# Cross-attention with a routed expert layer: the vector engine's order within a tile's period, and scores of tile 3 among the value heads

### What does this kernel compute?

```python
x = x + tanh(g_xattn) * (softmax(q(ln(x)) @ k(ctx).T / 8) @ v(ctx)  @ Wo + bo)   # 8 heads of 64
router = softmax(ln(x) @ Wr)            # 8 experts, one chosen per token (argmax)
h = gelu(ln(x) @ W1[e] + b1[e])         # 512 wide, exact gelu
x = x + tanh(g_ffn) * max(router) * (h @ W2[e] + b2[e])
```

### What does the change do?

DVE's order in a period t of the loop is new. Before, the period began with rsum(t), and the reciprocals were followed by the residual of tile t - 2, the next maximum and the rest. Now rsum(t + 1) is taken in mid-period, directly behind head_max(t + 2) and x_logits(t + 2). Work on SBUF (gate, mark_expert, count_tokens, scale_logits, max_logit, subtract_max, normalise_x) stands ahead of the maximum; copy_xT, piece, mark_maxima and first_maximum stand behind the reciprocals. The marks of a group are so split over two periods. In the head of the program TensorE takes scores(3) between value heads 5 and 6, and transpose_probs(1) ahead of the first pieces; DVE takes statistics(2), rsum(1), head_max(3), normalise_x(2) and statistics(3) earlier; the loops of both engines begin at t = 1. POOL takes invert_std1(2) one tile earlier. No instruction is added or left out.

```diff
             for t in range(1, T):
                 normalise(t)
-                if t == 2:
+                if t == 1:
                     invert_std1(2, 2 * TB, T)
...
             transpose_probs(0)
-            for h in range(4, H):
+            for h in range(4, 6):
                 values_of_head(h)
+            scores(3)
+            for h in range(6, H):
+                values_of_head(h)
+            transpose_probs(1)
             turn_piece(0)
             turn_piece(1)
-
-            for t in range(T):
-                if 2 < t + 2 < T:
+            transpose_x(2)
+
+            for t in range(1, T):
+                if 3 < t + 2 < T:
                     scores(t + 2)
                 if t % 2 == 0 and t // 2 + 2 < NPAIR:
                     transpose_x(t // 2 + 2)
                 if (k := piece_in(t)) is not None:
                     turn_piece(k)
-                if t >= 1:
+                if t >= 2:
                     transpose_probs(t)
-                    attend(t - 1)
+                attend(t - 1)
...
             normalise_x(1)
+            statistics(2)
             head_max(0)
...
             x_logits(2)
-            for h in range(2, H):
+            invert_sums(1)
+            for h in range(2, 6):
                 empty_vwT(h)
+            head_max(3)
+            x_logits(3)
+            for h in range(6, H):
+                empty_vwT(h)
+            normalise_x(2)
+            statistics(3)
             piece(0)
             piece(1)
-            invert_sums(1)
-            normalise_x(2)
-
-            for t in range(T):
+            aggregate(2 * TB, T)
+            copy_xT(2)
+
+            for t in range(1, T):
                 if t >= 2:
-                    invert_sums(t)
                     residual(t - 2)
                     residual_stats(t - 2)
                 if (g := group_of(t - 4)) is not None:
                     own_rank(g)
-                    own_place(g)
                     sum_exps(g)
-                    invert_sum(g)
                 if t >= 2:
                     aggregate_x2(t - 2)
-                if t in (0, 1):
-                    statistics(2 + t)
-                if 2 < t + 2 < T:
+                if (g := group_of(t - 4)) is not None:
+                    own_place(g)
+                    invert_sum(g)
+                    gate(g)
+                if (g := group_of(t - 3)) is not None:
+                    mark_expert(g)
+                    count_tokens(g)
+                    scale_logits(g)
+                if (g := group_of(t - 2)) is not None:
+                    max_logit(g)
+                    subtract_max(g)
+                if t % 2 == 1 and (t + 1) // 2 + 2 < NPAIR:
+                    normalise_x((t + 1) // 2 + 2)
+                if 3 < t + 2 < T:
                     head_max(t + 2)
                     if t + 2 == 2 * TB:
                         deviations(2, 2 * TB, T)
                     x_logits(t + 2)
+                if 1 < t + 1 < T:
+                    invert_sums(t + 1)
                 if t % 2 == 0 and t // 2 + 2 < NPAIR:
                     copy_xT(t // 2 + 2)
                 if (k := piece_in(t)) is not None:
                     piece(k)
-                if t == 1:
-                    aggregate(2 * TB, T)
-                if (g := group_of(t - 4)) is not None:
-                    gate(g)
-                if (g := group_of(t - 3)) is not None:
-                    scale_logits(g)
                 if (g := group_of(t - 2)) is not None:
-                    max_logit(g)
-                    subtract_max(g)
                     mark_maxima(g)
                     first_maximum(g)
-                    mark_expert(g)
-                    count_tokens(g)
-                if t % 2 == 1 and (t + 1) // 2 + 2 < NPAIR:
-                    normalise_x((t + 1) // 2 + 2)
 
             g = len(GROUPS) - 1
             residual(T - 2)
             residual_stats(T - 2)
+            mark_expert(g - 1)
+            count_tokens(g - 1)
             scale_logits(g - 1)
```

### What did one profiled run look like?

How to read it: one execution, slowest core, us unless ns; L and a number is a source line. 1 busy time by engine, 2 the same in 40 slices (tenths; PEclk the granted TensorE clock), 3 DMA queues, 4 the chain that set the end, 5 groups by cost and what they waited for, 6 DMA issues and landing times.

```text
span 157.3 us, 3428 instructions
## 1 busy us (share of the span) xinstructions
PE 128.6 (82%) x882; PEld 108.3 (69%) x883; DVE 89.4 (57%) x367; ACT 86.8 (55%) x423; POOL 70.6 (45%) x95
## 2 busy tenths in 40 slices
PE   7997996589997969796829766199999998999900
PEld 2574664478896949594629632099998997999900
DVE  0066766885877965787652897123545653555410
ACT  1362964058986778777871230046666665776600
POOL 6022200318363377766885774002443544455440
PEclk9999999699999999999995999758999999999996
DMA  4897992000000000000110011696566866861100
GB/s 118 195 290 131 242 291 75 2 0 0 0 4 0 0 19 17 23 19 17 34 36 21 17 34 52 155 271 183 129 192 195 247 162 176 244 194 40 39 0 0
DMA packets 15136, 15.21 MB, mean 97 GB/s; under 512 B 3355, under 2 KB 10495, under 8 KB 15120
## 3 DMA queue, kind: packets, MB, share of 16 engines
q1 hardware_dynamic: 12768, 12.62, 30.6%
q0 software_dynamic: 1248, 2.14, 4.0%
q10 hardware_dynamic: 1104, 0.27, 0.8%
HBM read 12.34 MB, written 3.13 MB: 98 GB/s over the span
## 4 chain that ended last, share of the span: by engine, by line
PE 44%; DVE 15%; issue 11%; DMA 10%; POOL 9%; SPq 5%; POOLq 1%; ACT 0%; DVEq 0%
PE bank L693 10%; PE bank L702 9%; PE bank L541 6%; POOL expert_rows L374 5%; DMA x_sb<-in_x_dram 5%; PE bank L514 5%; PE bank L516 4%; DMA erows<-expert_rows 4%; PE bank L627 3%; PE bank L528 3%; POOL probs L357 2%; DVE negmax L758 2%; DVE xn L747 2%; SPq L288 2%; DMA expert_rows<-rows,place_i 2%
## 5 line engine op out<-in xcount | busy, mean ns | idle before, releaser
L433 ACT ACTIVATE probs<-bank,negmax 128x77 f32<-128x77 f32 x128 | 36.7, 414 | 2.9 <-DVE negmax L758 2.9
L404 POOL DMA_INDIRECT out_dram<-eout,token_i x23 | 22.3, 971 | 32.7 <-DVE eout L1051 18.9
L481 ACT ACTIVATE hid<-bank,w_sb 128x128 f32<-128x128 f32 x92 | 26.3, 369 | 15.3 <-PE bank L693 15.3
L357 POOL TENSOR_TENSOR probs<-probs,rsum 128x616 f32<-128x616 f32 x16 | 19.5, 1220 | 28.9 <-DVE rsum L770 28.7
L433 ACT ACTIVATION_READ_ACCUMULATOR probs<-bank,negmax 128x1 f32 x128 | 31.7, 268 | 0.0
L693 PE MATMUL bank<-exT,w_sb 128*128 128x128 f32 x184 | 26.4, 290 | 0.1
L702 PE MATMUL bank<-w_sb,hid 128*128 x184 | 24.6, 279 | 0.0
L693 PEld LDWEIGHTS bank<-exT,w_sb 128*128 128x128 f32 x184 | 24.0, 204 | 0.5 <-ACT exT L474 0.4
L702 PEld LDWEIGHTS bank<-w_sb,hid 128*128 128x128 f32 x184 | 22.9, 196 | 0.0
L541 PE MATMUL bank<-vw,probsT 128*128 128x136 f32 (+1 forms) x160 | 22.4, 289 | 0.4 <-DVE rows L775 0.4
L422 ACT ACTIVATE probsT<-bank 128x512 f32<-128x512 f32 (+1 forms) x32 | 12.6, 454 | 17.7 <-PE bank L529 17.6
(11 more groups left out here) (124 smaller groups left out, 181.3 us busy)
## 6 DMA issues: line engine op xcount, KB each, us to landing
w_sb<-in_W1b_dram SPq DMA_DIRECT2D x23, 258.0 KB
erows<-expert_rows SPq DMA_DIRECT2D x23, 66.0 KB
x_sb<-in_x_dram SPq DMA_DIRECT2D x4, 256.0 KB, 7.1
expert_rows<-pad SPq DMA_DIRECT2D x8, 66.0 KB, 3.1
b_bc<-in_L_ffn_b_dram SPq DMA_DIRECT2D x1, 512.0 KB, 6.2
out_dram<-eout,token_i POOLq DMA_INDIRECT x23
wqT<-in_Wq_t_dram ACTq DMA_DIRECT2D x1, 256.0 KB, 4.1
wo_sb<-in_L_xattn_Wo_dram SPq DMA_DIRECT2D x1, 256.0 KB, 7.2
```

The source lines that it names most:

```text
L357: nc.gpsimd.tensor_tensor(v, v, rsum[:, t % 2, :].unsqueeze(2).to_broadcast([P, H, L]), ALU.mult)\
L404: nc.gpsimd.indirect_dma_start(out_rows, bass.IndirectOffsetOnAxis(token_i[:, k:k + 1], 0), eout[:, k, :], None, bounds_check=NTOK - 1, oo ...
L433: step = nc.scalar.activation(probs[:, s, h * L:(h + 1) * L], src, ACT.Exp, bias=negmax[:, s, h:h + 1], accum_out=exp_sums(t)[:, h:h + 1])
L481: nc.scalar.activation(hid[:, k % 2, c, :], bank[:, 2 + k % 2, c * P:(c + 1) * P], ACT.Gelu, bias=w1_sb[:, k, F + c:F + c + 1]).then_inc(h ...
```

### How long did it take before?

| | |
|---|---|
| median of 3 runs | 159.49 us (158.12 to 160.44) |
| the profiled execution | 159.29 us, of which the span from the first to the last instruction is 157.3 |
| mean granted TensorE clock | 0.949 of full speed |
| busy share of the span | TensorE 82%, DVE 57%, ScalarE 55%, POOL 45% |
| attention and routing, then experts | up to about 99 us, then 58 us |

### What was expected?

Bounds: a hole, a TensorE stage with gaps, then a POOL stage. Sum: 159.29 - 9.0 (gain) + 0.3 (tail) + 1.0 (two-operand work beside POOL) = 151.6 us; range 149.6 to 155.5.

### Faster or slower?

Faster: a run takes 4.4% less time than it did.

The changed kernel takes 152.13 us (median of 10 runs, 150.24 to 155.07), beside 159.1 us of the kernel before in the same comparison (10 runs, 157.34 to 160.44). The ratio is 0.9559, 95% interval 0.9509 to 0.9609: 4.4% faster. The forecast was 151.6 with a range of 149.6 to 155.5.

The account below looks back on a forecast made before the run.

Parts of the forecast that it names:

- What bounds: Attention part: a hole at 27.5 to 31.9 us, then a TensorE stage with gaps, then a POOL stage.
- The ledger: Predicted start times through head and loop, up to normalise(12) at about 63.9 instead of 72.88: gain 9.0 us.
- Two-operand work beside POOL: Loop: mark_maxima under a normalise is held to its end, about 0.9 us; loss 1.0, between 0 and 2.
- Loop: scores(t+2) no longer waits for late rsum(t), four waits costing 3.4 us; TensorE's own queue sets the period.
- POOL stage: From normalise(12), POOL's unchanged order sets the pace: 10.9 us to normalise(15) stay.
- Tail: Behind the loop, group 4's ranks stand ahead of attend(15), which comes about 0.4 later: loss 0.3 us.
- New wait: Mid-period rsum(t+1) waits for exps(t+1), which end 0.3 to 1.0 us before DVE arrives: cost 0, thin cover.
- Statistics(2): Head: 0.87 us of bn_stats before head_max(0), in DVE's 0.89 idle: cost 0, up to 1 if data late.
- The pow's move: invert_std1(2), 1.64 us, runs on POOL ahead of normalise(2), making it 0.7 late; nobody waits yet.
- The clock: Rival: TensorE's clock falls in the head, doubling turn_piece(2) and attend(0), +1.9, to 153.5 us; chance 0.17.
- the bound from tile 7 on: Rival: POOL binds from tile 7, about 3 us of the 9 not had, 154.5 us; chance 0.14.
- TensorE's waits for probs in tiles 8 to 11: Sign in the changed profile that the forecast is wrong: TensorE waiting for probs in those tiles.

Follow-up runs that it names:

- e1: Kernel before with only the new head; the loop keeps DVE's old order: 157.04 us, ratio 0.9898 to the kernel before.
- e2: Kernel before with only the new DVE order in the loop; old head: 155.41 us, ratio 0.9829 to the kernel before.
- e7: Changed kernel with POOL's scatters dealt out otherwise: one each at tiles 12 to 14, four at tile 15: 150.35 us, ratio 0.9484 to the kernel before.
- e3: Changed kernel with mark_maxima and first_maximum put ahead of the maximum, right behind subtract_max: 149.85 us, ratio 0.9468 to the kernel before.
- e9: Changed kernel with rsum(t+1) moved to the end of period t, behind copy_xT or piece and marks: 150.6 us, ratio 0.9401 to the kernel before.
- e11: Changed kernel with statistics(2) put back behind the value heads, next to statistics(3): 152.35 us, ratio 0.9583 to the kernel before.
- e5: Changed kernel plus an unused 8-element DVE tensor_tensor with two SBUF operands in each even period: 154.05 us.
- e6: Changed kernel plus an unused 8-element DVE tensor_reduce with one SBUF operand in each even period: 151.48 us, ratio 0.9559 to the kernel before.
- e4: Changed kernel with group 4's mark_expert and count_tokens put back ahead of residual(14): 151.81 us, ratio 0.9601 to the kernel before.

### Why was the prediction right, and where a step missed?

The measured 152.13 us lies 0.5 above the forecast. The head, the tail and POOL's stage came as reasoned; the loop's reason was wrong, and the gain of 9.0 us was too high by 0.6. In part the number is near by its base: the forecast took 7.7 us off 159.29, and 7.0 came off 159.1.

*What bounds.* Three stages with three limits: e1, e2 and e7 show each. The gains of head and loop are handed on nearly whole to POOL's stage (2.66 and 2.67, 4.33 and 4.05 us). In it POOL's order is worth 1.51 (e7); the holds that e3 takes away are worth 0.27 more there.

*The ledger.* It put rsum(2) at 30.5 (measured 30.67), scores(4) at 31.9 (32.32), rsum(8) at 50.4 (51.01). This execution began 0.57 late, so each is right within 0.4 either way. From there it slipped: rsum(12) was put at 63.45 and came at 65.50, 1.5 late, of which the priced holds are 1.0, and normalise(12) came at 66.24, where 64 to 65 was forecast (65.7 with the late start taken out). Without the holds the ledger promised 9.0 us at normalise(12); e3, which has nearly none, has 8.38.

*Two-operand work beside POOL.* Taken at the held end, 1.0 us between 0 and 2; removing it gives 1.17 at normalise(12) and 1.44 at normalise(15). The choice of the row with the same POOL instruction over those with a pow was the right one. But that row shows an instruction with one tensor in SBUF, so that it gave the right size for marks with two was in part luck. Two of the three marks were held longer than the 0.9 priced (1.90 and 1.60), as those holds began before the normalise's own row; a mark over 1 us was among the signs of being wrong. I had not seen that scale_logits of group 3 would be held too. Most lies in slack, as said: 3.9 us of stretching in the three marks cost 1.2, and what reached TensorE were the waits of 0.52 and 0.98 ahead of the ranks.

*Loop.* **This step missed in its reason.** I put the loop's gain down to the place of rsum, so that scores(t+2) no longer waits. The waits did go: none of TensorE's idle time behind 25 us is ended by rsum in the change, where it was 3.4 us. But e9 puts rsum back behind copies and marks and is not slower. What pays is that the small SBUF steps and normalise_x are out of the stretch between a maximum and the next rsum, 5.2 us from e1 to e9. Before, about 2 us of them stood there in the period that the earlier trace rows show, 46.50 to 48.65; now they stand ahead of the maximum, and DVE's idle time ahead of a maximum, up to 0.77 us from tile 4 on, is 0.21 at most.

*POOL stage.* 10.9 us priced from tile 12 to 15, 11.13 measured; e3, without the stretched marks, has 10.86.

*Tail.* Loss 0.3 at the end, 0.44 measured at attend(15). Its share in the time isn't resolved.

*New wait.* No DVE idle time ahead of an rsum in the loop is released by ScalarE in the changed trace: the thin cover held.

*Statistics(2).* Cost 0 where it is; e11 shows 0.78 if it stood elsewhere. The pow's move was priced at nothing and wasn't tried alone, but it shows as forecast: normalise(2) starts 0.93 us behind rsum(2), where most others start 0.3 behind theirs, and TensorE does not wait for it.

*Rivals.* The clock did not fall in the head: granted 1.00 from 27.5 to 31.9, with gaps of 0.79 and 0.67 us. POOL was not the bound from tile 7 on: it sat idle 2.68 us, waiting for rsum, ahead of the normalise at 48.31, and 1.39 ahead of the one at 62.71. TensorE's waits for probs in tiles 8 to 11, another of the signs, came to 0.21 us (60.21). Of the gain, 8.0 net at normalise(12) was forecast and 7.2 came; the median's fall of 7.0 agrees with the starts.

### What carries over to other kernels?

Between an engine's two steps on the critical loop (here maximum and reciprocals) let nothing stand that could run while the loop is elsewhere; the exact place of the reciprocals mattered less than what was taken from ahead of them. Before moving a small vector step beside a GpSimd instruction that streams SBUF, count its SBUF operands: with two, eight elements cost 1.1 us, with one 0.15. A fp32 tensor_scalar from SBUF to SBUF belongs on the list too: normalise_x was held with one. And gains made ahead of a stage with another bound are passed on, but stop there: look which engine's own order takes over, and deal its work out again.

### What did the runs show of the hardware that was not expected?

A two-operand instruction is held not only while the normalise's row lasts. The mark of 58.31 stood still during a scatter (57.84 to 58.90) with a ready normalise queued behind, and came free only at the end of that: 1.90 us. Beside a scatter with no normalise ready it is not held: in e7 a scale_logits took 0.16 us at 74.56 inside the scatter of 74.41 to 75.42. What the queued normalise takes before its row begins, and when, is open; no run tried it alone. Nor does every GpSimd instruction that reads SBUF hold such a one; here the measurement parts from the rule cited with e5 and e6. Inside the pow, two-operand instructions last 0.17 us, four times in the change (64.40, 71.81, 81.21, 81.42) and as the earlier trace rows show it before. Why is not shown.

The stretch behind tile 15 differs by up to 3.9 us between executions and kernels (70.78 to 74.63), and mostly with the granted clock: at the ends, e4 has 0.98 from normalise(14) to 8 us behind normalise(15) and 0.72 in the first 6 us of the expert tiles, the change 0.67 and 0.50. This is as large as the gains of most experiments here, which is why starts inside the trace tell more than the total time does.
